# A macaron transformer block on one core: x in four tiles, a tile per layernorm, new orders

### What does this kernel compute?

```python
x = x + 0.5 * ffn(layernorm(x))                 # ffn1
x = x + block(layernorm(x))                     # attn
x = x + 0.5 * ffn(layernorm(x))                 # ffn2

def ffn(x):     # w_gate, w_up: 384 x 128, w_down: 128 x 384, each int * (1 / 127)
    return (silu(x @ wg.T) * (x @ wu.T)) @ wd.T
def block(x):   # 16 heads of 8, rotary embedding, each row looks at the last 125
    h = layernorm(x) * norm1_w + norm1_b
    q, k, v = rope(h @ wq.T), rope(h @ wk.T), h @ wv.T
    x = x + (softmax(q @ k.T / sqrt(8) + mask) @ v) @ wo.T * ls1
    h2 = layernorm(x) * norm2_w + norm2_b
    return x + (gelu(h2 @ w1.T + b1) @ w2.T + b2) * ls2
```

### Which lines change?

x1 and x2 have four tiles instead of two, taken by the pair modulo 4. The tile `xn` (the layernorm's output) and the tiles `hT` (its transposition) are one set for each of the four layernorms; before, ffn1 and attn shared `xn`, gelu and ffn2 shared both. The waits that went with the shared tiles go to the new owner. The integer weights are loaded into `pT[1]` instead of three tiles of their own. The orders of all five engines and the table BANK are new; 64 `warm` matmuls in PE_FIRST are 47, and 32 in PE_LAST stay. GpSimd sets `vblk[1]` and `nparts[1]` to zero ahead of the first layernorm's part `rs`.

```diff
@@ -28,6 +28,8 @@
 CH, CF = HID // P, FF // P
 MASKED = -1e30
 
+DEEP = 4
+
 
...
 PE_FIRST = (
-    (0, "warm", 14), (0, "lnT", "ffn1"), (0, "warm", 4), (0, "gate", "ffn1", 0), (0, "gate", "ffn1", 1),
-    (0, "up", "ffn1", 0), (0, "gate", "ffn1", 2),
-    (0, "up", "ffn1", 1), (0, "up", "ffn1", 2), (0, "warm", 2), (0, "down", "ffn1"), (0, "warm", 20),
-    (0, "lnT", "attn"), (0, "warm", 10), (0, "qk", 0), (1, "lnT", "ffn1"),
-    (0, "qk", 1), (1, "gate", "ffn1", 0), (1, "gate", "ffn1", 1), (1, "up", "ffn1", 0), (1, "gate", "ffn1", 2),
-    (1, "up", "ffn1", 1), (1, "up", "ffn1", 2), (0, "max", 0, 0), (1, "down", "ffn1"), (0, "v"), (0, "max", 0, 1),
-    (0, "warm", 9), (0, "max", 1, 0), (1, "lnT", "attn"), (0, "warm", 5), (0, "max", 1, 1), (0, "nmT", 0),
...
+    (0, "warm", 14), (0, "lnT", "ffn1"), (0, "warm", 4), (0, "gate", "ffn1", 0), (0, "up", "ffn1", 0),
+    (0, "gate", "ffn1", 1), (0, "up", "ffn1", 1),
+    (0, "gate", "ffn1", 2), (0, "up", "ffn1", 2), (0, "warm", 5), (1, "lnT", "ffn1"), (0, "down", "ffn1"),
+    (1, "gate", "ffn1", 0),
+    (1, "up", "ffn1", 0), (1, "gate", "ffn1", 1), (0, "warm", 14), (0, "lnT", "attn"), (1, "up", "ffn1", 1),
+    (0, "warm", 3), (1, "gate", "ffn1", 2),
+    (1, "up", "ffn1", 2), (0, "qk", 0), (0, "warm", 4), (0, "qk", 1), (1, "down", "ffn1"),
+    (2, "lnT", "ffn1"), (0, "v"), (0, "max", 0, 0),
+    (2, "gate", "ffn1", 0), (2, "up", "ffn1", 0), (2, "gate", "ffn1", 1), (0, "max", 0, 1), (1, "lnT", "attn"),
+    (0, "warm", 3), (0, "max", 1, 0), (0, "nmT", 0), (2, "gate", "ffn1", 2), (2, "up", "ffn1", 1),
...
 )
 PE_ORDER = (
-    (2, "max", 0, 0), (5, "up", "ffn2", 2), (1, "down", "ffn1"), (2, "v"), (4, "lnT", "gelu"), (2, "max", 0, 1),
-    (3, "pv", 0), (2, "max", 1, 0), (5, "down", "ffn2"), (4, "w1", 0), (4, "w1", 1), (4, "w1", 2), (4, "w1", 3),
-    (1, "lnT", "attn"), (2, "max", 1, 1), (4, "w2"), (2, "nmT", 0), (1, "qk", 0), (0, "lnT", "ffn1"), (2, "main", 0, 0),
-    (3, "pv", 1), (2, "nmT", 1), (1, "qk", 1), (2, "main", 0, 1), (3, "wo"), (4, "lnT", "ffn2"), (0, "gate", "ffn1", 0),
-    (0, "gate", "ffn1", 1), (2, "main", 1, 0), (0, "up", "ffn1", 0), (0, "gate", "ffn1", 2), (4, "gate", "ffn2", 0),
-    (0, "up", "ffn1", 1), (2, "main", 1, 1), (4, "gate", "ffn2", 1), (4, "up", "ffn2", 0), (0, "up", "ffn1", 2),
-    (4, "up", "ffn2", 1), (4, "gate", "ffn2", 2),
+    (5, "w2"), (1, "gate", "ffn1", 2), (2, "qk", 0), (1, "up", "ffn1", 2), (3, "main", 0, 0), (4, "pv", 1), (2, "qk", 1),
+    (3, "max", 1, 1), (1, "down", "ffn1"), (5, "lnT", "ffn2"), (3, "main", 0, 1), (4, "wo"), (3, "nmT", 1),
+    (5, "gate", "ffn2", 0), (0, "lnT", "ffn1"), (3, "main", 1, 0), (5, "up", "ffn2", 0), (5, "gate", "ffn2", 1),
+    (5, "gate", "ffn2", 2), (5, "up", "ffn2", 1), (3, "main", 1, 1), (5, "up", "ffn2", 2), (2, "v"), (0, "gate", "ffn1", 0),
+    (4, "lnT", "gelu"), (2, "max", 0, 0), (5, "down", "ffn2"), (0, "up", "ffn1", 0), (0, "gate", "ffn1", 1),
+    (0, "up", "ffn1", 1), (2, "max", 0, 1), (3, "pv", 0), (4, "w1", 0), (4, "w1", 1), (4, "w1", 2), (1, "lnT", "attn"),
+    (4, "w1", 3), (2, "max", 1, 0), (2, "nmT", 0),
 )
 VE_FIRST = (
-    (0, "stat", "ffn1"), (0, "prep", "dequant"), (0, "prep", "ffn"), (0, "lo", "ffn1"), (0, "sg", "ffn1", 0),
-    (0, "prep", "down"), (0, "mul", "ffn1", 0), (0, "sg", "ffn1", 1), (0, "sg", "ffn1", 2), (0, "mul", "ffn1", 1),
...
+    (0, "stat", "ffn1"), (0, "prep", "dequant"), (0, "prep", "ffn"), (0, "lo", "ffn1"), (1, "stat", "ffn1"),
+    (0, "sg", "ffn1", 0), (0, "mul", "ffn1", 0), (0, "prep", "down"), (0, "sg", "ffn1", 1), (0, "mul", "ffn1", 1),
+    (0, "sg", "ffn1", 2), (0, "mul", "ffn1", 2), (0, "prep", "rest"), (1, "lo", "ffn1"), (0, "res", "ffn1"),
...
 )
 POOL_FIRST = (
-    (0, "prep", "nparts", 0), (0, "rs", "ffn1"), (0, "prep", "vblk", 1), (0, "prep", "nparts", 1), (0, "rs", "attn"),
-    (0, "us"), (1, "rs", "ffn1"), (0, "lo", "attn"), (0, "add", 0), (0, "add", 1), (2, "rs", "ffn1"),
...
+    (0, "prep", "vblk", 1), (0, "prep", "nparts", 1), (0, "rs", "ffn1"), (0, "prep", "nparts", 0), (1, "rs", "ffn1"),
+    (0, "rs", "attn"), (0, "us"), (0, "lo", "attn"), (2, "rs", "ffn1"), (0, "add", 0), (0, "add", 1), (1, "rs", "attn"),
...
 )
...
 SP_ORDER = (
-    (0, "load"), (6, "store"), (3, "vdma"),
+    (7, "store"), (0, "load"), (3, "vdma"),
 )
 BANK = {
-    ("max", 0, 0): "X", ("up", "ffn2", 2): "D2", ("down", "ffn1"): "D0", ("v",): "D1", ("lnT", "gelu"): "D0",
-    ("max", 0, 1): "X", ("pv", 0): "O", ("max", 1, 0): "X", ("down", "ffn2"): "D1", ("w1", 0): "D2", ("w1", 1): "D0",
-    ("w1", 2): "D1", ("w1", 3): "D2", ("lnT", "attn"): "D0", ("max", 1, 1): "X", ("w2",): "D2", ("nmT", 0): "D0",
-    ("qk", 0): "D1", ("lnT", "ffn1"): "D2", ("main", 0, 0): "X", ("pv", 1): "O", ("nmT", 1): "D0", ("qk", 1): "D1",
-    ("main", 0, 1): "X", ("wo",): "D2", ("lnT", "ffn2"): "D1", ("gate", "ffn1", 0): "D0", ("gate", "ffn1", 1): "D2",
-    ("main", 1, 0): "X", ("up", "ffn1", 0): "D0", ("gate", "ffn1", 2): "D1", ("gate", "ffn2", 0): "D2",
-    ("up", "ffn1", 1): "D0", ("main", 1, 1): "X", ("gate", "ffn2", 1): "D0", ("up", "ffn2", 0): "D1",
-    ("up", "ffn1", 2): "D2", ("up", "ffn2", 1): "D0", ("gate", "ffn2", 2): "D1",
+    ("w2",): "D1", ("gate", "ffn1", 2): "D2", ("qk", 0): "D0", ("up", "ffn1", 2): "D1", ("main", 0, 0): "X", ("pv", 1): "O",
+    ("qk", 1): "D0", ("max", 1, 1): "X", ("down", "ffn1"): "D2", ("lnT", "ffn2"): "D1", ("main", 0, 1): "X", ("wo",): "D0",
+    ("nmT", 1): "D1", ("gate", "ffn2", 0): "D2", ("lnT", "ffn1"): "D0", ("main", 1, 0): "X", ("up", "ffn2", 0): "D1",
+    ("gate", "ffn2", 1): "D0", ("gate", "ffn2", 2): "D2", ("up", "ffn2", 1): "D1", ("main", 1, 1): "X",
+    ("up", "ffn2", 2): "D0", ("v",): "D1", ("gate", "ffn1", 0): "D0", ("lnT", "gelu"): "D2", ("max", 0, 0): "X",
+    ("down", "ffn2"): "D0", ("up", "ffn1", 0): "D2", ("gate", "ffn1", 1): "D1", ("up", "ffn1", 1): "D0", ("max", 0, 1): "X",
+    ("pv", 0): "O", ("w1", 0): "D2", ("w1", 1): "D1", ("w1", 2): "D0", ("lnT", "attn"): "D2", ("w1", 3): "D1",
+    ("max", 1, 0): "X", ("nmT", 0): "D0",
 }
@@ -334,9 +339,6 @@
         wo = sb("wo", [P, D])
         w1 = sb("w1", [P, FF])
         w2 = sb("w2", [P, CF, D])
-        gate_i = sb("gate_i", [P, HID], I32)
-        up_i = sb("up_i", [P, HID], I32)
-        down_i = sb("down_i", [P, CH * D], I32)
         wdown = sb("wdown", [P, CH, D])
         cols = sb("cols", [P, 4 + CF])
         norm1 = sb("norm1", [P, 1])
@@ -351,10 +353,10 @@
         w12 = two("w1", [P, FF], F32R)
 
         x_in = two("x_in", [P, NT, D])
-        x1 = two("x1", [P, NT, D])
+        x1 = [sb(f"x1_{n}", [P, NT, D]) for n in range(DEEP)]
         u = two("u", [P, NT, D])
         x1b = two("x1b", [P, NT, D])
-        x2 = two("x2", [P, NT, D])
+        x2 = [sb(f"x2_{n}", [P, NT, D]) for n in range(DEEP)]
         LN = ("ffn1", "attn", "gelu", "ffn2")
         stats = {b: sb(f"stats_{b}", [P, NT, 6]) for b in LN}
 
@@ -366,11 +368,9 @@
         shift = {b: two(f"shift_{b}", [P, NT]) for b in LN}
         FRONT, BACK = 0, 1
         SIDE = {"ffn1": FRONT, "attn": FRONT, "gelu": BACK, "ffn2": BACK}
-        xn = two("xn", [P, NT, D])
+        xn = {b: sb(f"xn_{b}", [P, NT, D]) for b in LN}
         full = {b: sb(f"full_{b}", [P, TOK]) for b in ("attn", "gelu")}
-        hT = {b: two(f"hT_{b}", [P, TOK], F32R) for b in ("ffn1", "attn", "back")}
-        for b in ("gelu", "ffn2"):
-            hT[b] = hT["back"]
+        hT = {b: two(f"hT_{b}", [P, TOK], F32R) for b in LN}
         th = [sb(f"th{n}", [P, 2, TOK]) for n in range(2)]
         act = [sb("act0", [P, CH, TOK]), sb("act1", [P, CF, TOK])]
 
@@ -387,6 +387,8 @@
         nparts = two("nparts", [P, NB, G, BLK], BF16)
         nmT = two("nmT", [P, T], BF16)
         pT = two("pT", [P, G, MAIN_COLS])
+
+        gate_i, up_i, down_i = (pT[1][:, n, 0:HID].bitcast(I32) for n in range(3))
         psum = two("psum", [P, G, T])
         rden = sb("rden", [P, T])
         oT = two("oT", [P, TOK])
@@ -498,7 +500,7 @@
                 elif name == "store":
                     sp.wait_ge(out_done.sem, out_done.of(i))
                     sp.wait_ge(out_stored.sem, out_stored.of(i - 1))
-                    sp.dma_start(out_view[i], x2[par][:]).then_inc(out_stored.sem, 16)
+                    sp.dma_start(out_view[i], x2[i % DEEP][:]).then_inc(out_stored.sem, 16)
 
             walk(SP_FIRST, SP_ORDER, SP_LAST, part)
             sp.wait_ge(out_stored.sem, 16 * PAIRS)
@@ -540,7 +542,7 @@
                         pool.wait_ge(rest_ready.sem, 3)
                     pool.wait_ge(x2_done.sem, x2_done.of(i - 2))
                     pool.wait_ge(x1_done.sem, x1_done.of(i))
-                    pool.tensor_tensor(x1b[par][:], x1[par][:], b2l[:].unsqueeze(1).to_broadcast([P, NT, D]), ALU.add)\
+                    pool.tensor_tensor(x1b[par][:], x1[i % DEEP][:], b2l[:].unsqueeze(1).to_broadcast([P, NT, D]), ALU.add)\
                         .then_inc(xb_done.sem, 1)
                 elif name == "ux":
```

(108 more changed lines are left out.)

52 lines of the change are left out of this document (15 added, 37 removed), and 117 rows, old and new, of tables (PE_FIRST, PE_LAST, POOL_LAST, POOL_ORDER).

### What did one profiled run look like?

The page is one execution under the profiler, slowest core; times in us unless marked ns, Lnnn a source line. Parts: engine busy times, 40 slices in busy tenths (PEclk is TensorE's granted clock), DMA queues, the critical chain, the costliest instruction groups (busy, mean ns, idle before and its releaser), DMA issues.

```text
span 773.8 us, 26942 instructions
## 1 busy us (share of the span) xinstructions
PE 725.0 (94%) x10944; PEld 583.4 (75%) x10944; DVE 540.4 (70%) x1282; ACT 548.1 (71%) x975; POOL 573.1 (74%) x858
## 2 busy tenths in 40 slices
PE   7789898999999999999999999999999999889885
...
PEclk9999999999999999999999999999999999999999
...
DMA packets 55612, 16.69 MB, mean 22 GB/s; under 512 B 37696, under 2 KB 54976, under 8 KB 55488
## 3 DMA queue, kind: packets, MB, share of 16 engines
...
## 4 chain that ended last, share of the span: by engine, by line
PE 79%; ACT 9%; DVE 9%; issue 2%; POOL 1%; DMA 0%; DVEq 0%; ACTq 0%; POOLq 0%
PE D L767 12%; PE D L683 9%; PE bx L795 8%; PE bx L823 8%; PE D L864 8%; PE bo L835 7%; PE D L685 6%; PE D L684 6%; PE D L751 4%; PE bx L719 3%; DVE nm L979 3%; ACT L675 2%; PE bx L818 2%; ACT act L675 2%; PE D L849 2%
## 5 line engine op out<-in xcount | busy, mean ns | idle before, releaser
L979 DVE TENSOR_REDUCE nm<-bx 128x8 f32<-128x512 f32 (+4 forms) x160 | 146.2, 964 | 60.3 <-PE bx L725 50.4
L565 POOL TENSOR_TENSOR psum<-psum,pT 128x368 f32<-128x368 f32 (+1 forms) x192 | 162.5, 846 | 7.5
L658 ACT ACTIVATE pT<-bx 128x1872 f32<-128x1872 f32 x64 | 111.8, 1747 | 18.9 <-PE bx L725 11.6
L767 PE MATMUL D<-wdown,act 128*128 128x128 f32 x768 | 92.8, 278 | 3.0 <-DVE act L938 2.9
L767 PEld LDWEIGHTS D<-wdown,act 128*128 128x128 f32 x768 | 89.0, 192 | 8.0 <-DVE th L931 2.9
L931 DVE SCALAR_TENSOR_TENSOR th<-th,D 128x512 f32<-128x512 f32 x96 | 64.8, 684 | 40.1 <-ACT th L641 39.8
L567 POOL TENSOR_TENSOR psum<-pT 128x128 f32<-128x128 f32 (+2 forms) x160 | 88.6, 571 | 0.0
L641 ACT ACTIVATE th<-D 128x512 f32<-128x512 f32 x96 | 55.8, 592 | 36.1 <-PE D L685 31.2
L938 DVE TENSOR_TENSOR act<-th,D 128x512 f32<-128x512 f32 x96 | 64.6, 683 | 23.7 <-PE D L685 23.2
L795 PE MATMUL bx<-kT,qblk 32*128 32x156 f32 (+3 forms) x2048 | 77.0, 287 | 1.4 <-DVE nm L979 1.4
L795 PEld LDWEIGHTS bx<-kT,qblk 32*128 32x128 f32 x2048 | 68.3, 186 | 9.1 <-issue 5.9
...
## 6 DMA issues: line engine op xcount, KB each, us to landing
...
vblk<-vn SPq DMA_DIRECT2D x256, 16.0 KB, 1.9
...
```

Of the source, the lines that this page charges most:

```text
L565: pool.tensor_tensor(to, to, p[0], ALU.add).then_inc(acc_done.sem, 1)
L658: sc.activation(pT[w][:, :, at:at + wide], bxv[:, :, 0:wide], ACT.Exp, scale=HD ** -0.5).then_inc(exp_done.sem, 1)
L767: mm = pe.matmul(to[:, t * D:(t + 1) * D], act[SIDE[w]][:, n, t * P:(t + 1) * P], wdown[:, n], start=(n == 0), stop=(n == CH - 1))
L979: ins = ve.tensor_reduce(nm[w][:, run[0]:run[-1] + 1].rearrange("p b g -> p g b"), bxv[:, :, at:at + wide * len(run)].rearrange("p g (b c) ...
```

### What were the times without the change?

| | |
|---|---|
| time, median of 3 runs | 776.76 us (776.49 to 776.9) |
| the profiled execution | 775.59 us, span 773.8 us |
| granted TensorE clock, mean | 0.995 |
| TensorE busy | 725.0 us (94%) |
| GpSimd, ScalarE, VectorE busy | 573.1, 548.1, 540.4 us (74%, 71%, 70%) |

### What happened to the run time?

Change in run time: -1.3%.

The new kernel takes 766.51 us (median of 4 runs, 765.71 to 767.17) beside 776.83 us before: a ratio of 0.9871, 95% interval 0.9857 to 0.9884, so 10.3 us less. The profiled execution took 767.17 us and its span is 765.4 us, 8.4 us shorter than the span of before. The other 1.9 us lie outside the two traces: the profiled execution before, 775.59 us, was 1.2 us under the median of its kernel, and that after was the longest of its four.

A forecast was written before the change was run, and what follows sets the result against it. The prediction took TensorE, busy 94% of the span, to bound the kernel. From 776.8 us it subtracted 1.5 (zeroing), 2.5 (pair 1's FFN), 3 (earlier filling) and 1 (end) to get 768.8, predicting 769 us, range 760 to 777.

The forecast's parts named there:

- The middle, 0 give or take 3 us: Repeated middle rounds, TensorE busy 88.78 of 90 us: the new order changes the time by 0, give or take 3 us.
- hardly a wait on a reused tile lay on TensorE's path: Middle: the deeper x1, x2 and separate layernorm tiles remove waits, but almost none of these on TensorE's path.
- the wait for a gelu would only change its place: Middle: TensorE's largest wait, 6.0 us in eleven pieces for gelu to release a PSUM bank, stays, at the attention transposition.
- GpSimd's zeroing moved ahead of VectorE's casts, 1.5 us: Start: zeroing vblk in GpSimd's idle time ends the weight split up to 2 us sooner; 1.5 us counted.
- Pair 1's FFN in pair 0's gaps, 2.5 us: Start: pair 1's first FFN fills pair 0's gaps, 17 fewer matmuls of zeros, 3.7 us; 2.5 us counted.
- Earlier filling between 60 and 150 us, 3 us: From 60 to 150 us: earlier filling returns 3 of TensorE's 8.5 us idle there.
- The end, 1 us: End of the kernel, where the last pairs drain: 1 us less.
- 7 us were counted for the start: Start up to 150 us: terms of 1.5 us for zeroing, 2.5 for pair 1's FFN, 3 for earlier filling.
- The way to the other side: Repeated rounds: new wait cycle adds 1 us in each of ten, start returns only 4: 783 us; slower, chance 0.17.

### Why the prediction came out right, and which of its steps missed

The prediction was 769 us, 760 to 777, faster; the kernel takes 766.51 us beside 776.83. The direction held, and so did the place in the main, but of its terms three were mis-sized and one came to nothing.

**Main cause.** The gain comes from the new orders of the engines. With the old orders and the new tiles the kernel took 775.13 us beside 775.08 us for the kernel before. In the traces TensorE's loose time (idle, or busy with matmuls of zeros) fell from 39.0 to 33.0 us up to 150 us and from 28.8 to 25.0 us after 600 us; in between it rose by 2.1 us. At the start, pair 1's first FFN runs in the gaps of pair 0's first FFN and attention layernorm, and pair 2's between pair 0's scores. With pair 1's first FFN put back behind pair 0's attention transposition, the new kernel took 773.64 us, 7.2 us more than the 766.41 us of the new kernel with only GpSimd's zeroing put back, on the same chip. Pair 1's first FFN moved ahead in the old kernel, with the rest old, gave nothing: 775.33 us beside 774.84. So the early place of pair 1's FFN pays only together with other parts of the new start. That its partner is pair 2's FFN is read from the traces and was not tested alone; and part of the 7.2 us may be a wait of that run's own, as its VectorE list delayed pair 0's first maximum to 48.8 us, from 41.9 us before. Most of what its trace shows lies where the gaps are: from 20 to 40 us its loose time is 10.7 us, against 6.6 in the new kernel and 11.2 before.

**The middle, 0 give or take 3 us.** The step was that hardly a wait on a reused tile lay on TensorE's path, and that the wait for a gelu would only change its place. Both held. That wait was 4.7 us in nine pieces before the first matmul of a triple product, and is 7.3 us in ten before the attention transposition, so the middle even lost a little: loose time from 150 to 600 us went from 6.4 to 8.5 us. That x2 in four tiles and the layernorms' own tiles are only room was shown too: with only x1 deepened the kernel took 766.51 us, a ratio of 0.9893 to the kernel before on its chip.

**GpSimd's zeroing moved ahead of VectorE's casts, 1.5 us.** This step failed; it gave nothing that can be told. With the zeroing back beside the casts the kernel took 766.41 us, 0.9892 of the kernel before; with it ahead and x1 alone deepened, 0.9893. The cast does shorten, from 2.79 to 1.05 us, and the first gate product starts 0.8 us earlier. But the new list of VectorE puts pair 1's statistics ahead of pair 0's first part on the gate, and these start only at 13.24 us, when pair 1's input has landed, and at 13.00 us with the zeroing back. The prediction followed the early chain to the split weights and not on to the next wait on VectorE. The Trainium skill says under "Who interferes with whom" in "SBUF — State Buffer" that VectorE and GpSimd share a pair of SBUF ports, that a cast can enter a mode that uses it, and that the one that issues first then holds it for its whole instruction while the other is blocked. The trace agrees: in the run with the zeroing put back, the cast that started at 6.64 us with the memset at 6.53 us took 2.79 us where its like took 0.35. It ended at 9.43 us, 0.22 us after the second of two memsets back to back.

**Pair 1's FFN in pair 0's gaps, 2.5 us.** This step held in kind, and the term was mis-sized: up to 60 us the loose time fell by 5.0 us, and the kernel with this FFN put back was 7.2 us slower, in part perhaps by the wait named above. It was sized by the 17 matmuls of zeros that fell away, 3.7 us. It should have been sized by the loose time of the stretch: 20 - 15.61 busy + 6.80 of zeros is 11.2 us from 20 to 40 us before, and 6.6 after. But that gain alone could not be kept, as the old kernel with this FFN moved ahead shows: it gained 3.3 us from 20 to 40 us and lost 2.9 us from 40 to 60 us. The refilling from 40 to 60 us was no term of the sum.

**Earlier filling between 60 and 150 us, 3 us.** This term was too large: the loose time there fell by 1.1 us.

**The end, 1 us.** Loose time after 600 us fell from 28.8 to 25.0 us, and it did so too in the kernel with pair 1 put back (24.9), so this gain is separate from the start. It lies ahead of the last drain: before 690 us the loose time is 5.4 us before and 1.9 after, and after 690 us 23.4 and 23.1. Two waits of TensorE between 600 and 690 us account for most of these 3.5 us: one of 1.5 us for the low part of a layernorm's transposition is gone, and those for exponentials fell from 1.6 to 0.3 us. With the new tiles and the old orders both remain at 1.6 us. Which moved part removes them stays open. The one attempt, the old end behind the new middle, took 787.08 us through waits at the seam and decides nothing.

The errors partly cancelled, which was luck: 7 us were counted for the start and 6.0 came in loose time, 1 for the end and 3.8 came, and the middle took 2.1. In all 8 us were counted, the traces show 8.4, and the medians 10.3. The way to the other side was a new wait of the transposition for a gelu, at 1 us for each repeated round. That wait did come, about 0.7 us in each of ten rounds, but it took the place of one of about 0.5 us, and the middle lost 0.2 us a round.
